# Attention pass of a graph kernel: the multiplication of gathered rows by their weights moved from VectorE to ScalarE

**Profiler page.** One profiled execution on the slowest core, in us unless ns is written; L12 is line 12 of the kernel. 1 busy time (PEld: TensorE's weight loads), 2 busy tenths in 40 slices (PEclk: granted clock), 3 DMA queues, 4 the chain that ended last, 5 costly groups with the idle time before them and its releaser, 6 DMA issues. The chain is left out here.

```text
span 8181.2 us, 84218 instructions
## 1 busy us (share of the span) xinstructions
PE 4432.4 (54%) x22318; PEld 2820.2 (34%) x22318; DVE 4796.6 (59%) x8983; ACT 791.9 (10%) x2298; POOL 4923.9 (60%) x5013
## 2 busy tenths in 40 slices
PE   2166666666666666332000999734444444436999
PEld 2155454444544454231000544422222222222223
DVE  7699999999999999678930000123333333325555
ACT  1011111111111111010000000011111111100000
POOL 6777777777777777677775000177777777761000
PEclk8555555555555555555555999756666666668999
DMA  9633333333333333300002988433333333333332
GB/s 329 232 97 102 96 97 97 101 97 97 99 100 97 97 100 98 102 8 1 0 0 61 387 315 314 165 97 106 105 105 105 106 104 106 103 84 120 119 118 90
DMA packets 463691, 973.12 MB, mean 119 GB/s; under 512 B 161870, under 2 KB 246854, under 8 KB 443199
## 3 DMA queue, kind: packets, MB, share of 16 engines
q1 hardware_dynamic: 299184, 831.57, 28.1%
q0 software_dynamic: 160848, 118.47, 9.5%
q10 hardware_dynamic: 3496, 21.03, 0.7%
HBM read 597.56 MB, written 373.05 MB: 119 GB/s over the span
## 5 line engine op out<-in xcount | busy, mean ns | idle before, releaser
L754 POOL DMA_INDIRECT ga_rows<-table,all_src x1568 | 1541.1, 983 | 491.7 <-issue 470.0
L125 POOL DMA_INDIRECT adj<-gr_value,gr_cell x1568 | 1530.5, 976 | 492.2 <-issue 481.1
L1263 POOL DMA_INDIRECT em_rows<-table,em_index x1568 | 1479.5, 944 | 486.9 <-issue 454.2
L120 DVE TENSOR_SCALAR_CACHE_REDUCE gr_same<-gr_key,gr_query 128x784 bf16<-128x784 f32 (+31 forms) x1568 | 1186.1, 822 | 1.7 <-issue 1.3
L1348 PE MATMUL li_acc<-li_adj,li_parts 128*64 128x512 f16 (+1 forms) x5733 | 673.9, 372 | 705.8 <-DMA li_adj<-adj 684.5
L1699 DVE TENSOR_TENSOR_SCAN em_run<-em_flags,em_run,em_ps_m 128x512 f32<-128x512 bf16 x196 | 250.8, 1280 | 1336.5 <-PE em_ps_m L1680 1336.5
L1247 PE MATMUL ga_ps_r<-all_ident,ga_scaled 128*128 128x128 f32 x2352 | 583.8, 420 | 765.3 <-DVE ga_run L932 765.3
L1247 PE MATMUL em_ps_r<-all_ident,em_rows 128*128 128x128 f32 x784 | 218.7, 435 | 1118.0 <-DMA em_rows<-table,em_index 1118.0
L932 DVE TENSOR_TENSOR_SCAN ga_run<-ga_keep,ga_entry,ga_ps_r 128x512 f32<-128x512 bf16 x588 | 730.4, 1271 | 69.5 <-DVE ga_entry_d L927 38.1
L1247 PEld LDWEIGHTS ga_ps_r<-all_ident,ga_scaled 128*128 128x128 f32 x2352 | 474.3, 224 | 854.0 <-issue 837.9
L1247 PE MATMUL ga_ps_b<-all_ident,ga_run 128*128 128x128 f32 x2352 | 586.8, 399 | 300.8 <-ACT ga_back L817 300.0
(11 more groups left out here) (351 smaller groups left out, 6357.2 us busy)
## 6 DMA issues: line engine op xcount, KB each, us to landing
li_adj<-adj SPq DMA_DIRECT2D x147, 1632.0 KB, 8.9
sums_heads<-ga_back SPq DMA_DIRECT2D x196, 800.0 KB, 3.6
adj<-gr_zero SPq DMA_DIRECT2D x102, 784.0 KB, 4.6
filled<-gr_zero SPq DMA_DIRECT2D x196, 256.0 KB
em_fill<-filled SPq DMA_DIRECT2D x196, 256.0 KB, 3.5
em_flags<-flags SPq DMA_DIRECT2D x392, 128.0 KB, 3.5
sums<-em_back SPq DMA_DIRECT2D x196, 256.0 KB, 2.1
dt_adj<-adj SPq DMA_DIRECT2D x49, 896.0 KB, 4.7
```

Source lines behind the costliest of these rows:

```text
L120: return nc.vector.tensor_scalar(self.same[:, slot, 0:upto], self.key[:, run, 0:upto], self.query[:, run, at], 0.0, ALU.is_equal, ALU.add, ...
L125: return pool.indirect_dma_start(d["adj"], bass.IndirectOffsetOnAxis(self.cell[:, run, e:e + 1], 0), self.value[:, run, e:e + 1], None)
L754: pool.indirect_dma_start(rows[:, b, u * TW:(u + 1) * TW], None, d["table0"], bass.IndirectOffsetOnAxis(m.src[:, c * U + u:c * U + u + 1], ...
L1263: pool.indirect_dma_start(rows[:, b, slot(u) * D:(slot(u) + 1) * D], None, table, bass.IndirectOffsetOnAxis(index[:, b, u:u + 1], 0)).then ...
```

**Starting point.**

| quantity | before |
|---|---|
| median of 3 executions | 8218.03 us (8207.54 to 8227.17) |
| the profiled execution | 8183.02 us, span 8181.2 us |
| PE busy | 4432.4 us (54%) |
| DVE busy | 4796.6 us (59%) |
| ACT busy | 791.9 us (10%) |
| POOL busy | 4923.9 us (60%) |
| `L754` gathers, POOL, 1568 | 1541.1 us, mean 983 ns |
| `L125` indirect writes, POOL, 1568 | 1530.5 us, mean 976 ns |
| `L120` counts, DVE, 1568 | 1186.1 us |
| `L932` scans, DVE, 588 | 730.4 us, mean 1271 ns |
| `L916` multiplications, DVE, 588 | 372.9 us, mean 689 ns |
| `L817` copies, ACT, 588 | 344.0 us, mean 585 ns |

**Computes.**

```python
h = jnp.maximum(_layernorm(x, axis=-1), 0.0)
...
logits = a_src[src] + a_dst[dst] + a_edge
logits = jnp.where(logits >= 0, logits, NEG_SLOPE * logits)
lmax = jax.ops.segment_max(logits, dst, num_segments=N)
ex = jnp.exp(logits - lmax[dst])
denom = jax.ops.segment_sum(ex, dst, num_segments=N)
alpha = ex / denom[dst]
msgs = alpha[:, :, None] * xs[src]
out = jax.ops.segment_sum(msgs, dst, num_segments=N)
```

**Modification.** ScalarE multiplies the rows: for each head eight instructions of 128x64 values (24 for a chunk), each with the column of weights as its scale, where VectorE used one instruction of 128x512. It does so right after it has written the weights of the same chunk. VectorE's three instructions for each chunk are gone. The values, their buffers and the semaphore that announces them are the same.

```diff
             def step(k, j):
                 if now := stage(k, j, 5):
...
                     nc.scalar.activation(weight[:, b, :, :], arg[:, b % 2, :, :], ACT.Exp).then_inc(weight_ready, 1)
+                    act.wait_ge(weight_ready, upto(c))
+                    act.wait_ge(rows_in[b], (r + 1) * (16 * U))
+                    for hd in range(HEADS):
+                        act.wait_ge(rows_t, items(c, hd, 2 * HEADS))
+                        for u in range(U):
+                            st, i = divmod(u, PER)
+                            ins = nc.scalar.activation(scaled[:, b % 2, hd, slot(u) * D:(slot(u) + 1) * D], rows[:, b, u * TW:u * TW + D], ACT.Copy,
+                                                       scale=weight[:, b, i, st * HEADS + hd:st * HEADS + hd + 1])
+                        ins.then_inc(scaled_ready, 1)
...
             def step(k, j):
-                if now := stage(k, j, 3):
-                    c, r, b = now
-                    dve.wait_ge(weight_ready, upto(c))
-                    for hd in range(HEADS):
-                        dve.wait_ge(rows_t, items(c, hd, 2 * HEADS))
-                        nc.vector.tensor_tensor(scaled[:, b % 2, hd, :].rearrange("p (i s w) -> p i s w", i=PER, s=STREAMS),
-                                                rows[:, b, :].rearrange("p (s i w) -> p i s w", s=STREAMS, i=PER)[:, :, :, 0:D],
-                                                weight[:, b, :, :].rearrange("p i (s a) -> p i s a", s=STREAMS)[:, :, :, hd].unsqueeze(3).broadcast_to([P, PER, STREAMS, D]),
-                                                ALU.mult).then_inc(scaled_ready, 1)
```

More of the change, by code:

```diff
@@ L809, in _ @@
             act.sem_inc(back_d_ready, BUFS)
+            act.sem_inc(scaled_ready, HEADS * BUFS)
             def step(k, j):
@@ L899, in _ @@
                 dve.sem_inc(sem, BUFS)
-            dve.sem_inc(scaled_ready, HEADS * BUFS)
             dve.sem_inc(run_ready, HEADS * BUFS)
```

**Effect.** The edit saved 0.78% of the run time.

The kernel after the change took 8156.4 us (median of 5 executions, 8127.42 to 8159.11) against 8215.62 us before (8207.47 to 8227.17). The ratio is 0.9922, with a 95% interval of 0.9903 to 0.9942: 0.8% faster, 59 us by the medians. The profiled execution took 8156.05 us, with a span of 8154.2 us.

A forecast was written before the change was run, and what follows sets the result against it. The prediction took GpSimd's issue of indirect DMAs to bound the attention pass, at 15.4 us a chunk. Of 63 us from shorter gathers it took 55 us as gain, with ScalarE's work adding no wait: 8163 us, between 8135 and 8220.

The forecast's parts named there:

- VectorE's 370 us: Attention pass: 196 chunks x 1.9 us of VectorE time removed; claimed not to come back as a gain.
- the 1.9 us for each chunk: VectorE's three multiplications (L916), 3 x 0.63 us for each chunk; claimed not to be on the path by themselves.
- its own 0.3 us of issue: Idle time ahead of each GpSimd indirect DMA in the attention pass, 0.3 us, put down to issue alone.
- 63 us as the most: Gain in 196 chunks at 0.32 us each, if the multiplications cause the long gathers.
- 8 x 0.04 us for each chunk: Gathers of a chunk: mean 984 ns against 0.94 us for one beside the scans; 0.32 us a chunk.
- a stretch that remains: Gathers: some stretch may remain or come from other VectorE operations, so 55 us taken instead of 63 us.
- 0.25 us each, 6 us for 24: ScalarE's new instructions of 64 columns: some 0.25 us each, 6 us for 24, fewer if they overlap.
- 2.7 us for a chunk: ScalarE's work before the change: about 2.7 us of a chunk's 15.4 us, with 13.2 us idle waiting for TensorE.
- The feared doubling: ScalarE: scale read from memory doubles each small instruction to 0.5 us, 17.5 us a chunk, 8630 us; slower by over 0.2%: 0.09.
- the gather of 1.43 us: Gather said to be under way when the L916 multiplication starts, 1.43 us; a later one beside the scans, 0.94 us.
- if the multiplications cause the long gathers: Condition for the attention-pass gain: removing VectorE's multiplications then gives 0.32 us a chunk, 63 us in 196 chunks.

**Why the prediction was right.**

- **The cause of the gain.** The change took 55 to 59 us off because VectorE's multiplications of 128x512 values with both inputs in SBUF had held up GpSimd's gathers, and GpSimd's issue of indirect DMAs is the bound of the attention pass. With the multiplications on ScalarE, the mean gather fell from 984 to 949 ns and a chunk from 15.41 to 15.13 us, 0.28 us in each of 196 chunks, 55 us. Gather by gather, 149 of 1568 had been held up, by 52.7 us together. Three such multiplications put back on VectorE, on constants and with a result that nobody reads, brought the time back to 8207.6 us (before: 8212.0 us beside it). The same three with one input in PSUM left it at 8156.3 us, and a single one of 128x1536 in their place made it 8415.4 us.
- **That VectorE's 370 us would not come back.** The prediction set aside the 1.9 us for each chunk that VectorE is relieved of, since GpSimd waited for no engine and only its own 0.3 us of issue stood between its instructions. That was right: VectorE's wait for gathered rows grew from 106.5 to 319.4 us in 2000 us, and with the same load of VectorE, but one input in PSUM, the whole gain stayed. VectorE was busy for 92% of that stretch before the change and GpSimd for 76%, yet VectorE, the busier one, was the one that waited for the other, and not the bound.
- **The size.** The prediction took 63 us as the most, from 8 x 0.04 us for each chunk, kept 55 us of it in case some of the stretch remained, and forecast a gain of 55 us, to 8163 us. The median is 8156.4 us. Its 0.04 us was the mean gather's distance from an undisturbed 0.94 us; measured, it was 984 - 949 = 35 ns, since many gathers beside VectorE's counts take 0.96 to 0.97 us with or without the multiplications. GpSimd's busy time fell by 53.8 us. Between medians the change shows 59 us; at equal clock in the last stage it is 8183 - 8127 = 56 or 8212 - 8157 = 55 us. That the forecast gain of 55 us fits to the microsecond is partly luck: the 63 us were too many, as the undisturbed mean is 0.949 us and not 0.94 us, and the 8 us taken off for a stretch that remains happened to make up for it, though no stretched gather was left.
- **ScalarE.** Its small instructions were put at 0.25 us each, 6 us for 24; 24 take 5.84 us. The 0.25 us fit only the distance from one to the next, 0.24 us: each by itself takes 333 ns and overlaps its neighbour. ScalarE's own work before was put at 2.7 us for a chunk, but it was 2.2 us (287.9 us in 130 chunks), which only adds room. The gap before its next copy held them with 3.8 us to spare. With an eighth of them the program took 8159.8 us against 8156.4 us, so the full load is free. The feared doubling of an instruction whose scale lies in memory, which would have led to 8630 us, didn't occur: 64 values with such a scale go at 0.24 us each.
- **The order in time, which the prediction had wrong.** It said that the gather of 1.43 us was under way when the multiplication started. Its own rows show the opposite: the multiplication starts at 2021.67 us and the gather at 2021.76 us. The difference is the mechanism, which the prediction took as an open condition ("if the multiplications cause the long gathers") and didn't work out. A gather under way is not disturbed (0.94 to 0.97 us); one that begins at least 0.05 us after the multiplication's start, while it runs, waits and ends 0.81 to 0.84 us after it. One instruction of 128x1536 in place of three of 128x512 settled it: the hold grew with the instruction, from at most 0.5 us to 1.6 us, and the time went to 8415.4 us.
- **Who holds whom.** The page "SBUF — State Buffer", section "Who interferes with whom", of the Trainium skill says that a VectorE instruction with two SBUF inputs contends with a GpSimd instruction that reads SBUF. Its section "SBUF: two separate sides" calls the shared pair of ports an exclusive lock, held for the whole instruction by whichever starts first. Where VectorE starts first the traces agree: gathers that began up to 0.04 us after the multiplication took 0.94 to 0.97 us, those that began 0.05 us after it or later up to 1.47 us, and with an input in PSUM none took over 0.99 us. Where GpSimd starts first they don't: in 77 of the 196 chunks before the change the first multiplication began while an indirect DMA was being issued, and it took 0.68 to 0.72 us all the same.

**What to carry to other kernels.**

Where two engines are both busy most of the time, find out which one waits for the other before an instruction is moved: here the relief of the busier VectorE was worth nothing by itself, and 1.75 to 1.9 us of added VectorE time for each chunk cost 0, 51 or 259 us by where an input lay and how long one instruction was. Where GpSimd's issue of indirect DMAs is the bound, look for its longest instructions and for what VectorE starts just ahead of them: two SBUF inputs in a large elementwise instruction were the sign here. Give such work to ScalarE where it idles, read one input from PSUM, or at least keep each instruction short.

**What the runs showed of the hardware that was not expected.**

The holds came more often than an even spread would make them. GpSimd issued a gather each 1.25 us, and only one that began 0.05 to 0.47 us after the first multiplication was caught by it; spread evenly, that would be 0.42 / 1.25, about a third of the chunks. Yet the first multiplication caught a gather in 141 of the 196 chunks, and the second or third in 8 more. VectorE's work on a chunk begins when the rows that GpSimd fetched have landed, which would tie the multiplications to the gathers and make the collision repeat. That this is the reason isn't shown: no other phase was tried.

The hold is not a matter of gathers or of two inputs alone. The indirect writes were held too, as the addition of the second layer shows above. So they were beside a VectorE instruction with a single SBUF input, there `L1210`, which takes the larger of a value and zero; the timeline of the kernel after the change:

```profile
3825.92 0.43 DVE L1210 TENSOR_SCALAR all_h<-all_h 128x512 f32<-128x512 f32 x1
3826.15 1.01 POOL L125 DMA_INDIRECT adj<-gr_value,gr_cell  x1 [0.30 <-issue]
```

The write ended some 0.8 us after it, as the other held ones did. The counts (`L120`) and the scans (`L932`) of the attention pass, with which most gathers overlap, held none up: after the change none took over 0.99 us.

The Trainium skill's page "SBUF — State Buffer", section "Who interferes with whom", also reports that a tensor_tensor did not stall a DMA, and infers the reason: it takes only the read side of the shared pair, while generating descriptors needs the write side. The indirect gathers here differ: they were stalled, by up to 1.6 us. They take their row numbers from an SBUF tile (`all_src`), and reading those would need the read side; no run here separates that read from the rest.

The last 200 us of the program have two lengths, whatever the kernel. TensorE's small transforms at the end, by line, before and then after the change:

```profile
L1887 PE MATMUL dt_acc<-dt_border,dt_pick 128*128 128x64 f32 x128 | 19.5, 275 | 0.0
```

```profile
L1887 PE MATMUL dt_acc<-dt_border,dt_pick 128*128 128x64 f32 x128 | 33.7, 418 | 0.0
```

They took 275 ns in the one profiled execution, at a mean granted clock of 0.98 in that stretch (nearly all of it at the 2.4 GHz level), and 418 ns in the other, at 0.83 (part of it at 1.2 GHz). The profiles of the four experiments fit: 275 ns in the one whose execution lay on its kernel's lower level (128x1536), 421 ns in the three on the upper. In the 200 us before, TensorE was busy for 197.8 us in both, at 0.99 and 1.00. The stretch took 28 us more, which is the distance between the two levels of the times. Why some executions keep the clock and others do not stays open; a difference of 30 us between two single executions of this program says nothing.
